# Moving one bank of diagonal score blocks from place 1 to place 3 of a head's order

### What is the reference?

```python
q, k, v = split_heads(layernorm(h) @ W_attn + b_attn, P_q, P_k, P_v)   # 8 x 12 heads, 8 wide
scores = einsum('bhqd,bhkd->bhqk', q, k) / sqrt(8)
scores = scores * causal - 10000.0 * (1.0 - causal)
ctx = einsum('bhqk,bhkd->bhqd', softmax(scores), v)
```

### What does the change do?

The tuple that orders the banks of the first pass gets the second diagonal bank at index 3, behind the two banks of the pair (7, 0). The text banks stay after index 1; the reductions and the ring positions follow the same tuple.

```diff
-BANKS = ((DIAG, 0), (DIAG, 1), *((kind, big) for big in PAIRS for kind in (FOUR, REST)), None)
+PAIR_USES = tuple((kind, big) for big in PAIRS for kind in (FOUR, REST))
+BANKS = ((DIAG, 0), *PAIR_USES[0:2], (DIAG, 1), *PAIR_USES[2:], None)
 TEXT_AFTER = 1
```

### Where does the old version spend its time?

How to read it: one execution, slowest core, us unless ns; L and a number is a source line. 1 busy time by engine, 2 the same in 40 slices (tenths; PEclk the granted TensorE clock), 3 DMA queues, 4 the chain that set the end, 5 groups by cost and what they waited for, 6 DMA issues and landing times.

```text
span 1282.8 us, 39330 instructions
## 1 busy us (share of the span) xinstructions
PE 1141.0 (89%) x15183; PEld 759.5 (59%) x15183; DVE 981.7 (77%) x2176; ACT 788.9 (61%) x1595; POOL 386.3 (30%) x1056
## 2 busy tenths in 40 slices
PE   6869999989999999999999999999988777767775
PEld 6658888845555555555555555555545555555554
DVE  2435555469989998899888999898947887887874
ACT  0211221215887888878888888888746766765774
POOL 5000010011121211211212122111105777775673
PEclk8979999968999999999999999999987988887978
DMA  9357777721403224132141321413201021210100
GB/s 277 68 150 215 214 222 207 209 78 36 88 23 73 61 44 87 30 69 65 41 82 34 72 66 35 83 39 101 60 10 38 26 77 44 69 59 14 49 29 28
DMA packets 84719, 104.94 MB, mean 82 GB/s; under 512 B 18200, under 2 KB 72633, under 8 KB 82587
## 3 DMA queue, kind: packets, MB, share of 16 engines
q1 hardware_dynamic: 84450, 102.39, 31.3%
q0 software_dynamic: 96, 0.20, 0.0%
HBM read 64.03 MB, written 37.81 MB: 79 GB/s over the span
## 4 chain that ended last, share of the span: by engine, by line
PE 64%; DVE 13%; POOL 11%; issue 4%; ACT 4%; DMA 2%; SPq 1%; POOLq 0%; DVEq 0%; ACTq 0%
PE psum L1498 20%; PE psum L1469 12%; PE psum L1304 9%; DVE blocks L1088 4%; PE psum L1336 4%; PE psum L1475 3%; PE psum L1430 3%; DVE textmax L1077 2%; PE psum L1407 2%; POOL dq L811 2%; POOL sd L779 2%; PE psum L1342 2%; PE psum L1413 2%; POOL root L780 1%; PE psum L1410 1%
## 5 line engine op out<-in xcount | busy, mean ns | idle before, releaser
L942 ACT ACTIVATE shared<-psum 128x512 f32<-128x512 f32 x960 | 505.5, 583 | 137.4 <-PE psum L1475 112.3
L1088 DVE TENSOR_REDUCE blocks<-psum 128x4 f32<-128x512 f32 (+1 forms) x768 | 422.9, 615 | 51.6 <-PE psum L1430 51.6
L1469 PE MATMUL psum<-qs,ks 51*128 51x512 bf16 (+7 forms) x1728 | 327.9, 280 | 9.6
L1498 PE MATMUL psum<-shared,vs 128*9 128x160 f32 (+8 forms) x6144 | 283.7, 295 | 0.0
L1430 PE MATMUL psum<-ks,qs 51*128 51x512 bf16 (+1 forms) x960 | 223.2, 324 | 6.4 <-DVE textmax L1077 6.1
L1475 PE MATMUL psum<-below,halves 64*128 64x64 bf16 (+3 forms) x1920 | 206.8, 195 | 0.0
L1469 PEld LDWEIGHTS psum<-qs,ks 51*128 51x128 bf16 x1728 | 128.5, 94 | 129.7 <-ACT shared L942 78.5
L1498 PEld LDWEIGHTS psum<-shared,vs 128*9 128x9 f32 x6144 | 131.1, 90 | 73.3 <-issue 49.8
L1475 PEld LDWEIGHTS psum<-below,halves 64*128 64x128 bf16 x1920 | 149.4, 95 | 26.0 <-issue 0.6
L1304 PE MATMUL psum<-shared 128*128 128x192 f32 x768 | 137.1, 337 | 22.7 <-DMA shared<-in_xT 19.3
L742 POOL COPY nmsort<-nmax 128x4 f32<-128x4 f32 x96 | 17.9, 186 | 448.3 <-DVE nmax L1067 447.8
(11 more groups left out here) (158 smaller groups left out, 1834.3 us busy)
## 6 DMA issues: line engine op xcount, KB each, us to landing
shared<-in_xT SPq DMA_DIRECT2D x15, 1536.0 KB, 8.6
context<-av SPq DMA_DIRECT2D x96, 118.1 KB, 1.9
qs<-q_parts SPq DMA_DIRECT2D x96, 99.0 KB
ks<-k_parts SPq DMA_DIRECT2D x96, 99.0 KB
embedded<-shared SPq DMA_DIRECT2D x16, 384.0 KB, 9.1
shared<-embedded SPq DMA_DIRECT2D x8, 768.0 KB, 5.1
q_parts<-shared SPq DMA_DIRECT2D x16, 288.0 KB, 2.7
k_parts<-shared SPq DMA_DIRECT2D x16, 288.0 KB, 3.6
```

What stands on the lines that cost most here:

```text
L942: nc.scalar.activation(w32[:, n * BANK:n * BANK + CHUNK_W[n]], s2P[(seq * NS2 + n) % RING3][:, 0:CHUNK_W[n]], ACT.Exp).then_inc(exp_done, 1)
L1088: nc.vector.tensor_reduce(blocks[:, x, at:at + many], by_block[:, 0:many], AX_X, ALU.max, negate=True).then_inc(s1_read, 1)
L1469: last = mm(place[:, at:at + w], kk[:, keys], q[:, P * j + a:P * j + a + w], start=True, stop=True, skip_group_check=True)
L1498: last = mm(place, value, mine, start=j == (NT if c == 0 else NT - 1), stop=True, skip_group_check=True)
```

### How long did it take before?

| what | before |
| --- | --- |
| median of 3 runs | 1285.13 us (1284.32 to 1292.07) |
| profiled execution, its own time | 1284.64 us |
| its span in the profile | 1282.8 us |
| PE busy | 1141.0 us (89%) |
| DVE busy | 981.7 us (77%) |
| ACT busy | 788.9 us (61%) |
| POOL busy | 386.3 us (30%) |
| exponentials, L942 (ACT) | 960 of 583 ns |
| reductions of banks without diagonal, L1088 (DVE) | 768 of 615 ns |
| reductions of diagonal banks, L1082 (DVE) | 192 of 687 ns |

### What was predicted before the run?

PE was taken to bound the attention stage. Step 1 gives back 0.21 us and step 3 keeps 0.05 us: net 0.16 us per head, 15 us in 93 heads, so 1269 us, range 1256 to 1283 us.

### Faster or slower?

New time over old: 0.984, so faster.

| | before | after |
| --- | --- | --- |
| median, 6 runs each | 1285.87 us (1284.32 to 1292.07) | 1267.44 us (1263.8 to 1269.5) |
| profiled execution, its own time | 1284.64 us | 1267.81 us |
| its span | 1282.8 us | 1266.0 us |

The ratio of the times is 0.984, with a 95% interval from 0.9811 to 0.9868: 1.3 to 1.9% faster, 18.4 us by the medians.

A forecast was written before the change was run, and what follows sets the result against it.

The forecast's parts named there:

- What bounds: Attention stage: PE bounds, busy 97.55 of 100 us; time ahead of step 2 counts, for which ACT idles 0.90 us per head.
- Step 1's gain: Step 1, ahead of the value products: 0.57 us falls to about 0.36 us with four blocks, 0.21 us less per head.
- Step 3's cost: Step 3 takes the diagonal bank: 768 extra columns, 0.33 us, mostly hidden by PE's 0.28 us wait; 0.05 us per head stays.
- The forecast microsecond or two from DVE in heads with text: DVE's 0.46 us wait shortens as a four-block bank is ready before the value products; maybe a microsecond or two gained.
- The strongest way to the other side: Step 3: slack isn't real, nothing overlaps the last 768 columns; 0.33 against 0.21 us loses 0.12 us per head, 1296 us.

### Why the prediction held in the total, and where it missed

A head's period has ten steps (0 to 9); in each, PE interleaves a chunk of scores for the exponentials on ACT with one bank of scores for the maxima on DVE. A bank's place is its index in the order of the banks. The main cause: the second diagonal bank (1280 columns, others 512 or 384) left step 1, where its columns were on the path, and went to step 3, ahead of a wait in which PE would have stood still anyway. That took 0.18 us out of each head, and 93 x 0.18 = 16.7 us; the spans differ by 16.8 us, the medians by 18.4 us. The forecast was 1269 us (1256 to 1283), measured were 1267.44 us.

That 16.7 and 16.8 us agree so closely is in part chance. In the profiled execution of the kernel after, two heads took 0.98 and 0.54 us more than others of their kind. The first head of the stage took 0.9 us less than before (7.27 against 8.17 us between its exponential of step 2 and the next head's). From 300 to 301 us PE was busy throughout in both kernels, at a granted clock of 0.50 (1.2 GHz) before and 0.89 after: the first head ran 2.8 us of its time at the low level before and 1.0 us after, and half of the difference, 0.9 us, is an estimate of what that cost. The order of the banks is not shown to have moved the clock.

**What bounds.** It named PE, and the stretch up to the exponential of step 2, for which ACT idles 0.90 us a head. That held: ACT's wait fell to 0.71 us, by as much as the head. Leaving the two mask products (768 columns) of this bank out in the old order, with wrong maxima, gave the same gain (ratio 0.9847, a head 6.34 us), though DVE then reduces the same banks in the same order as before.

**Step 1's gain, forecast 0.21 us, measured 0.18 us.** The prediction had step 1 last 0.57 us before and 0.36 us after, its 832 columns of scores and masks. Both are too short. From the first product of its scores to the first value product, step 1 took 0.65 us before (722.97 to 723.62) and takes 0.47 us after (705.23 to 705.70). The 0.57 us had been read between two pieces of the chain of waits, and the first of them isn't the step's start. The errors are nearly alike and mostly cancel in the difference. Step 1 stays longer than its columns; it has many small products, but no run shows that they are the reason.

**Step 3's cost: this step failed in its sizes.** The prediction had 768 extra columns lengthen PE's work by 0.33 us, let a 0.28 us wait of the weight loads hide most of it, and kept 0.05 us. Neither size was right. From step 2's start to the end of the last product ahead of step 5, PE needed 1.01 us before (725.40 + 0.24 - 724.63) and needs 1.14 us after (707.47 + 0.38 - 706.71), by modelled ends. So the extra is 0.13 us, because the bank's last columns overlap the scores of step 4 in the other half of the array: over steps 2 to 4 the scores have 1920 columns, the maxima banks 1408 before and 2176 after. The 256 by which they now exceed the scores are 0.11 us at 0.43 ns a column (512 columns take 0.38 us, 256 take 0.27 us). The gap on PE was 0.14 us (725.78 - 725.64), not 0.28: the idle time of the weight loads begins while matmuls still run. Both sizes were too large, and nothing of the bank's cost stays where 0.05 us was forecast; that the sum came out near the truth in spite of them is luck. With the bank's masks left out of the new order the time is the same (ratio 0.9856 against 0.984, intervals overlapping), so what the masks cost at place 3 is hidden in full.

**The forecast microsecond or two from DVE in heads with text didn't come.** By medians a head with text took 7.21 us before and takes 7.03 us after, the same 0.18 us less as the others. With the masks left out it takes 7.03 us in the old order and in the new one, so DVE's order gives nothing. The stage is 604.0 and 603.0 us long in these two, and that 1.0 us lies in its first head (8.29 and 7.24 us), which ran 3.3 and 0.9 us of its time at the clock of 0.50.

**The strongest way to the other side** was that step 3's extra would exceed the slack, 1296 us. It was wrong in saying that nothing overlaps the bank's last 768 columns; they overlap step 4's scores. The loss needs a place with nothing to hide the bank: with it at place 5, behind the wait and ahead of value products, step 5 grew from 1.33 to 1.59 us and the kernel was as slow as before (1289.68 us against 1288.7 us, ratio 0.9999). Place 3 is itself nearly full: 0.01 us lies between the modelled end of the last product at 707.85 and step 5's load at 707.86.

**PE's busy share is no measure of what PE limits.** It rose from 97.55 to 99.81 of 100 us with the change, and fell to 97.66 with the masks left out, at the same time per head. The Trainium skill, "Perfetto Trace Analysis", section "Identifying the Most-Contended Engine", says that TensorE's matmul busy share is not a good measure of how close one is to the roofline. The trace agrees, by these 2.15 points without effect.

### What carries over to other kernels?

In a pipeline where two engines wait for each other by turns, split the period at the points where an engine truly waits, and compare starts from one such point to the next: work moved to just ahead of a wait of the same engine is free up to the gap, if it doesn't delay what ends the wait (at place 2 the bank held up that very exponential and cost 0.16 us a head), and work just behind the wait is paid in full. Size that gap from the end of the last matmul, not from the idle time of the weight loads. Where two streams share TensorE by halves of its rows, look at the steps behind an extra piece too: if more work of the other half follows, the piece overlaps it (768 columns more cost 0.13 us in step 3, whose own scores they exceed by 736 columns, 0.32 us); if products over all rows follow, as behind steps 1 and 5, only the piece's own step hides it (448 columns of excess gave 0.18 us, 576 gave 0.26 us). A busy share of 99.8% doesn't say that removing work helps; here 768 columns less per head gave nothing in one place and 1.5% in another.

### What did the hardware show?

TensorE reports its products done in the order in which the program issues them, also across the two halves of its rows, but it doesn't start them in that order. In step 3 of the kernel before, the program issues the 512 columns of scores first and the 384-column product for the maxima second. Its timeline has them the other way round:

```profile
724.87 0.32 PE L1430 MATMUL psum<-ks,qs 51*128 51x384 bf16 x1
...
724.94 0.38 PE L1469 MATMUL psum<-qs,ks 51*128 51x512 bf16 x1
```

The 384 columns end at 725.19 us by their duration, the scores at 725.32 us. The semaphore update that reports the 384 columns stands in the trace (the views above don't list it) at 725.34 us: 0.15 us behind their own end, 0.02 us behind the end of the scores. Both figures are also the medians of 92 heads. The update of a product with nothing ahead of it that ends later, the last scores mask of step 2, comes 0.01 us behind its end in the same heads.

With the bank at place 2 this costs time. The last mask product of step 2's scores (96 columns) started at 525.13 us and by its duration of 0.20 us ended at 525.33 us, but its semaphore update came at 525.51 us and the exponential started at 525.53 us. The diagonal bank's 512-column mask product, issued just ahead of it at 525.11 us and with no data for that exponential, ended at 525.49 us. In all 93 heads of that run the update lies 0.02 us behind the end of the 512 columns, and at least 0.17 us behind the 96 columns' own. In the kernel after, where no 512-column product stands just ahead, the exponential starts at 707.21 us, 0.03 us behind the modelled end of the last scores mask (706.98 + 0.20).

The Trainium skill, "TensorE: Matmul & The Clock Gate", section "The mechanism", says that matmuls start and end strictly in the order of the program, without reordering. The traces agree for the ends, by these updates. They disagree for the starts: the 384 columns started 0.07 us ahead of the scores that the program issues before them, in 69 of 92 heads. For a scheduler it means that a long product issued ahead of a short one delays the short one's reader, even when they use different halves of the rows. The ends of single products are modelled, the updates are events of the trace. No run moved that one mask product alone, so how much of place 2's 11.2 us is due to it is not measured by itself.
